# VectorE writes the six copies of a token's row in the second norm, and GpSimd's copies go

## The chip, the cores and the metric

The kernel runs on one core of a Trainium2 chip. The metric is the device time of one launch in microseconds (us). A core has five engines that run their own instruction streams and meet at semaphores: TensorE (PE, its weight loads PEld), VectorE (DVE), ScalarE (ACT), GpSimd (POOL) and SyncE (SP), which here only issues transfers. Transfers (DMAs) are also issued by ScalarE and, as indirect ones, by GpSimd.

## The reference

A transformer block over x of 16 batches x 256 tokens x 256 features, modulated per batch by c (shift, scale and gate for each half):

```python
h = layernorm(x) * (1 + ca) + sa
x = x + ga * attention(h)             # 16 heads of 16, softmax over 256 tokens
h = layernorm(x) * (1 + cb) + sb      # the second norm
x = x + gb * (routed(h) + shared(h))  # 32 experts (96 wide), the 6 best per token, and a shared one
```

The router takes a sigmoid of `h @ gate_w`, keeps the six largest scores of a token and divides them by their sum. The six experts' outputs of a token are added with these weights.

## The kernel before

The program has two blocks. The first does attention, the second norm and the routing, and it scatters the tokens' rows, sorted by expert, into a table in device memory (`xs_scratch`). The second loads that table in blocks of 256 rows, runs the experts, scatters their results and combines them. The second block starts when all engines have left the first.

The first block is a pipeline over the 16 batches. In step t, `body` gets the batches n0 = t+1, n1 = t, n2 = t-1, n3 = t-2, n4 = t-3, n5 = t-4 and n6 = t-5, so that one batch is normed, another projected, two are in attention, n4 gets its second norm, n5 is routed and n6 is scattered. Each engine runs through a step in an order written out by hand; VectorE, TensorE and ScalarE go through 16 slots (h or i from 0 to 15, one for each head).

What matters around the change, for the batch that each stage has in hand:

- **VectorE, slot h.** In each slot it reduces the scores of a head of n2 to a maximum (L676). At h = 6 and 7 it makes x1 of n4 and the moments, and ends with a seed for 1/sqrt (L653). At h = 12 comes the second norm of n4: `modulated` (L659, two instructions into `h2t`), then `shifted` (L666, two instructions from `h2t` to `h2t`). At h = 12 to 15 it goes on with the routing of n5 and writes the places of the rows, `slot_u` (L777). In the next step's h = 0 it takes up the router's exponentials (L711).
- **GpSimd.** At the start of a step: a subtraction for n1 (L375); then for n5 a wait until the scatters of the batch two earlier have landed, a wait for the second norm, two copies of `h2t` into `rows`, each writing the six copies of 128 tokens' rows (L382), and the column of row numbers (L385, L388). Then three scatters of n6 (L352), two subtractions for n1 (L396), Newton's steps for 1/sqrt (L367, L369, after the seed), the first norm of n0 (L405), small copies (L412 to L420), and the other nine scatters of n6 (L352). A scatter is an indirect DMA of 128 rows of 264 numbers.
- **TensorE, slot i.** Scores of n2 twice (L880 for the maximum, L890 for the exponentials); at i = 13 the transposes of `h2t` of n4 (L869), at i = 15 the router's logits (L1008), and at i = 0 of the next step the first scores of the next batch, which wait for `q_st` and `k_st`, loaded by SyncE (L296, L302).
- **SyncE.** In order: x of n0, x4 and modbc of n4, the parts of q and k of n1 to memory, x1 of n4, then `q_st` and `k_st` of n1, and h2 of n4.

`rows` has two halves, chosen by the batch's parity (`n.p`). `xs_stored[p]` counts the landed scatters of a half (16 for each DMA), `n.pair` is n // 2, and `n.done()` is the count after batch n.

Of the kernel before, what the change touches and what calls it, by code (L numbers as in the profile page):

```python
# [107 lines left out]
def attention(nc, x, cT, wmod, wqT, wkT, wvT, woT, bq, bk, bv, bo, spiral, helix, gate_w, h2_dram, x1_dram, modr_dram,  # L108
# [3 lines left out]
    with ctx:  # L112
# [3 lines left out]
        def sem(name):  # L116
# [93 lines left out]
            wk_done rank_ready rb_done rank_used slots_ready  # L210
            cm1_ready cm4_ready x4_loaded x1_stored h2_stored
            modT_ready modT_done modr_stored bc_loaded h2t_half h2t_ready base_set masks_set rows_set
            rows_copied ids_put ids_next pad_set
            pool_apart dve_apart sp_apart""".split()
        s = {n: sem(n) for n in names}
        x_loaded = [sem(f"x_loaded{i}") for i in range(2)]
# [104 lines left out]
        def _(pool):  # L321
# [24 lines left out]
            def scatter(n, tiles):  # L346

                wait_apart(pool, s["slots_ready"], n.done(), s["pool_apart"])
                wait_apart(pool, s["rows_copied"], n.done(TT), s["pool_apart"])
                wait_apart(pool, s["ids_put"], n.done(), s["pool_apart"])  # L350
                for j, k in tiles:
                    g.indirect_dma_start(  # L352
                        out=xs_dram, out_offset=bass.IndirectOffsetOnAxis(ap=slot_u[:, n.p, j, k:k + 1], axis=0),
                        in_=rows[:, n.p, j, k], in_offset=None, bounds_check=E * ER - 1, oob_is_err=False)\
                        .then_inc(xs_stored[n.p], 16)
# [15 lines left out]
            def step(n0, n1, n2, n3, n4, n5, n6, m):  # L371
                if n1:
                    pool.wait_ge(s["h1_ready"], n1.done())
                    ge(pool, s["v_ready"], n1.n)
                    g.tensor_tensor(h1_lo[:], h1[:], h1_hi[:].bitcast(F32), ALU.subtract)\  # L375
                        .then_inc(s["h1_lo_ready"], 1)
                if n5:

                    wait_apart(pool, xs_stored[n5.p], n5.pair * 16 * TT * TOPK, s["pool_apart"])
                    wait_apart(pool, s["h2t_ready"], n5.done(), s["pool_apart"])  # L380
                    for j in range(TT):
                        g.tensor_copy(rows[:, n5.p, j, :, 0:D], h2t[:, j].unsqueeze(1).broadcast_to([P, TOPK, D]))\  # L382
                            .then_inc(s["rows_copied"], 1)
                    wait_apart(pool, s["ids_next"], n5.done(), s["pool_apart"])
                    g.tensor_copy(rows[:, n5.p, :, :, IDC:IDC + 1].bitcast(U32), idf[:].unsqueeze(3))\  # L385
                        .then_inc(s["ids_put"], 1)
                    wait_apart(pool, s["ids_put"], n5.done(), s["pool_apart"])
                    g.tensor_scalar(idf[:], idf[:], float(S * TOPK), None, ALU.add).then_inc(s["ids_next"], 1)  # L388
                if n6:
                    scatter(n6, [(0, k) for k in range(3)])  # L390
                if n1:

                    for i, name in enumerate(("q_evac", "k_evac")):
                        pool.wait_ge(s[name], n1.done())
                        ge(pool, s["qk"[i] + "_stored"], n1.n * 64)
                        g.tensor_tensor(qk_lo[:, i], qk[:, i], qk_hi[:, i].bitcast(F32), ALU.subtract)\  # L396
                            .then_inc(s["qk_split"], 1)
                if n0 or n4:
                    newton(m)
                if n0:  # L400

                    ge(pool, s["zT_ready"], n0.n)
                    wait_apart(pool, s["rstd"], m.done(12), s["pool_apart"])
                    for i in range(TT):
                        ins = g.tensor_scalar(z[:, i], xs[:, n0.p, i], mv[:, i, 0:1], rs[:, i:i + 1],  # L405
                                              ALU.subtract, ALU.mult)
                    ins.then_inc(s["z_ready"], 1)
                if n3:

                    ge(pool, s["mod_done"], 1)  # L410
                    wait_apart(pool, s["h2_ready"], n3.n - 1, s["pool_apart"])
                    g.tensor_copy(cm4[:, n3.p, 0:12], mod[:, bass.ds(n3.n, 1)].rearrange("p a c -> p (a c)"))\  # L412
                        .then_inc(s["cm4_ready"], 1)
                    pool.wait_ge(s["cm4_ready"], n3.done(2, 1))
                    g.tensor_tensor(cm4[:, n3.p, 12:14], cm4[:, n3.p, GATE1:GATE1 + 2], bo_sb[:], ALU.mult)\
                        .then_inc(s["cm4_ready"], 1)
                if n0:
                    ge(pool, s["mod_done"], 1)
                    wait_apart(pool, s["h1_ready"], n0.n - 1, s["pool_apart"])
                    g.tensor_copy(cm1[:, n0.p], mod[:, bass.ds(n0.n, 1)].rearrange("p a c -> p (a c)"))\  # L420
                        .then_inc(s["cm1_ready"], 1)
                if n6:
                    scatter(n6, [(0, k) for k in range(3, TOPK)] + [(1, k) for k in range(TOPK)])
# [126 lines left out]
        def _(dve):  # L550
# [109 lines left out]
                                                 in1=modbc[:, 1], op0=ALU.subtract, op1=ALU.mult)  # L660
                return ins

            def shifted():

                for i in range(TT):
                    ins = v.scalar_tensor_tensor(out=h2t[:, i], in0=h2t[:, i], scalar=rs[:, TT + i:TT + i + 1],  # L666
                                                 in1=modbc[:, 0], op0=ALU.mult, op1=ALU.add)
                return ins

            def reduce(n2, h):  # L670
# [36 lines left out]
            def route(n5, i):  # L707
# [63 lines left out]
                if i == 14:  # L771
                    dve.wait_ge(s["routed"], n5.done(len(ROUTED), ROUTED["place"]))
                    v.tensor_reduce(slot_f[:], place[:].rearrange("p t e k -> p t k e"), axis=AX.X, op=ALU.add)\
                        .then_inc(s["routed"], 1)
                    wait_apart(dve, s["rows_copied"], n5.done(TT), s["dve_apart"])
                    dve.wait_ge(s["routed"], n5.done(len(ROUTED), ROUTED["slotf"]))
                    v.tensor_copy(slot_u[:, n5.p], slot_f[:]).then_inc(s["slots_ready"], 1)  # L777

            def step(n0, n1, n2, n3, n4, n5, n6, m):
                for h in range(H):  # L780
# [36 lines left out]
                    if n4 and h == 12:  # L817
                        dve.wait_ge(s["rstd"], m.done(12))
                        ge(dve, s["z2T_ready"], n4.n)
                        ge(dve, s["rows_copied"], n4.n * TT)  # L820
                        dve.wait_ge(s["bc_loaded"], n4.done(16))
                        modulated().then_inc(s["h2t_half"], 1)
                        wait_apart(dve, s["h2t_half"], n4.done(), s["dve_apart"])
                        shifted().then_inc(s["h2t_ready"], 1)
                    if n3 and h in (14, 15):
                        normalise(n3, 1, h - 14)
                    if n3 and h == 0:
# [9 lines left out]
        def _(pe):  # L837
# [105 lines left out]
            def step(n0, n1, n2, n3, n4, n5, n6, m):  # L943
# [4 lines left out]
                for i in range(H):  # L948
# [48 lines left out]
                            .then_inc(s["rank_ready"], 1)  # L997
                    if n4 and i == 13:
                        pe.wait_ge(s["h2t_ready"], n4.done())
                        transposes(use(2, "h2_ready", n4.done()), h2t).then_inc(s["z2T_ready"], 1)  # L1000
                    if n3 and i == 14:
                        transpose_heads(n3, 1)
                    if n4 and i == 15:
# [551 lines left out]
```

## Time and profile before

| what | us |
|---|---|
| time, median of 3 runs | 1434.07 (1433.93 to 1437.51) |
| the profiled execution | 1440.38, its span 1438.6 |
| attention block, from the span's start | 0 to 831.0 |
| expert block | 831.0 to 1438.6 |
| busy in the span | PE 959.9, PEld 853.3, DVE 882.9, ACT 585.4, POOL 768.8 |

The span is the time from the first to the last instruction. The profile is of one execution, whose own time is 6.3 us above the median. A busy share is an average over stages whose limits differ, so it does not tell which engine a stage waits for. In a timeline row the numbers are the start and the length in us; then come engine, line, operation, output<-input, shapes and count, and in brackets the idle time of the engine before it and what ended that. A DMA_INDIRECT row of POOL is the issue of a transfer, not the transfer. The chain that ended last, followed back from the last instruction, reaches back to 830.9 us, where the expert block begins.

### The profile page before, as it was taken

The page shows a single profiled execution, that of the slowest core. Times are in us where ns is not written, and L with a number is a line of the kernel's source. Part 1 is how long each engine was busy: PE and PEld are TensorE (multiplying, and loading weights), DVE is VectorE, ACT ScalarE, POOL GpSimd, SP SyncE. Part 2 cuts the span into 40 slices and gives each one's busy share as a digit, 9 for nine tenths or more (in the row PEclk, how much of TensorE's full clock was granted, in tenths as well). Part 3 has the DMA queues.
Part 4 walks back from the last instruction along what each step waited for, and adds up shares of the span by engine and source line. Part 5 has one row for each costly group of instructions (what it writes and reads, how often), then busy time and mean ns, then how long its engine had stood idle before and what let it go on. Part 6 is the DMA issues. An engine that isn't in the chain of part 4 may idle for free. (4 is left out here: it accounts for less than half of the span.)

```text
span 1438.6 us, 25703 instructions
## 1 busy us (share of the span) xinstructions
PE 959.9 (67%) x7037; PEld 853.3 (59%) x7037; DVE 882.9 (61%) x2081; ACT 585.4 (41%) x1248; POOL 768.8 (53%) x1057
## 2 busy tenths in 40 slices
PE   4266577676686666787683003889999999946663
PEld 4244466555475555565462003879889988946663
DVE  4134476556576555675454022898777877839998
ACT  2134355433354433454230012666666666622220
POOL 4222234555665555655367600888888888822222
PEclk9567888777878777787565555999999999987775
DMA  5333334345543445444322297445555555366774
GB/s 128 95 98 104 115 107 122 130 145 155 155 135 128 134 146 158 148 137 135 115 94 99 90 331 248 155 148 168 173 186 169 175 182 171 99 219 228 261 275 146
DMA packets 137041, 223.35 MB, mean 155 GB/s; under 512 B 18367, under 2 KB 109673, under 8 KB 132844
## 3 DMA queue, kind: packets, MB, share of 16 engines
q1 hardware_dynamic: 110156, 165.74, 38.0%
q0 software_dynamic: 21408, 51.18, 9.6%
q10 hardware_dynamic: 5376, 5.25, 1.1%
q8 instruction: 43, 0.70, 0.2%
q14 instruction: 58, 0.48, 0.1%
HBM read 130.59 MB, written 98.10 MB: 159 GB/s over the span
## 5 line engine op out<-in xcount | busy, mean ns | idle before, releaser
L1419 PE MATMUL ps_gu<-x_hi,gu_s 128*96 128x256 f32 x1272 | 290.1, 313 | 57.3 <-DVE act L1400 47.2
L676 DVE TENSOR_REDUCE mx<-ps 128x2 f32<-128x512 f32 x256 | 174.4, 683 | 236.4 <-PE ps L880 236.1
L1186 POOL DMA_INDIRECT yk_scratch<-y_sb,ids x254 | 270.2, 1064 | 70.9 <-issue 52.9
L880 PE MATMUL ps<-k_st,q_st 80*128 80x256 f32 x512 | 137.4, 357 | 167.1 <-issue 116.3
L1419 PEld LDWEIGHTS ps_gu<-x_hi,gu_s 128*96 128x96 f32 x1272 | 207.4, 182 | 59.8 <-issue 44.1
L517 ACT ACTIVATE pt<-ps 128x512 f32<-128x512 f32 x256 | 150.3, 598 | 209.2 <-PE ps L890 92.8
L352 POOL DMA_INDIRECT xs_scratch<-rows,slot_u x192 | 191.3, 996 | 71.0 <-issue 70.7
L880 PEld LDWEIGHTS ps<-k_st,q_st 80*128 80x128 f32 x512 | 97.7, 236 | 190.0 <-issue 176.4
L1419 PE MATMUL ps_gu<-x_lo,gu_s 128*96 128x256 f32 x636 | 192.8, 303 | 0.0
L890 PE MATMUL ps<-q_st,k_st 80*128 80x256 f32 x512 | 132.8, 348 | 30.6 <-DMA q_st<-max_scratch 25.0
L1433 PE MATMUL ps_x<-ident,xin 128*128 128x128 f32 x508 | 82.1, 285 | 82.7 <-DMA xin<-xs_scratch 69.2
L890 PEld LDWEIGHTS ps<-q_st,k_st 80*128 80x128 f32 x512 | 96.3, 233 | 55.3 <-DMA q_st<-max_scratch 25.5
L1419 PE MATMUL ps_y<-wd_s,a_hi 96*128 96x256 f32 x636 | 120.1, 284 | 5.1 <-DVE a_lo L1403 3.9
L375 POOL TENSOR_TENSOR h_lo<-h,h_hi 128x512 fp32r<-128x512 f32 x16 | 20.4, 1274 | 190.0 <-ACT h_hi L440 190.0
L1336 DVE CAST gu_s<-wres 128x768 fp32r x127 | 75.8, 597 | 74.2 <-PE ps_gu L1419 64.1
L1419 PEld LDWEIGHTS ps_gu<-x_lo,gu_s 128*96 128x96 f32 x636 | 116.1, 183 | 0.0
L1433 PEld LDWEIGHTS ps_x<-ident,xin 128*128 128x128 f32 x508 | 57.3, 144 | 94.9 <-DMA xin<-xs_scratch 77.9
L1419 PEld LDWEIGHTS ps_y<-wd_s,a_hi 96*128 96x128 f32 x636 | 100.4, 194 | 5.5 <-DVE a_lo L1403 4.1
L1341 DVE TENSOR_TENSOR x_lo<-ps_x,x_hi 128x512 fp32r<-128x512 f32 x127 | 85.8, 676 | 28.7 <-ACT x_hi L1227 28.5
L1419 PE MATMUL ps_y<-wd_s,a_lo 96*128 96x256 f32 x318 | 89.2, 281 | 0.0
L530 ACT ACTIVATE nmx<-ps_m 4x256 fp32r<-4x256 f32 x64 | 23.6, 369 | 159.2 <-PE ps_m L913 159.2
L1227 ACT ACTIVATE x_hi<-ps_x 128x512 fp32r<-128x512 f32 x127 | 74.6, 587 | 33.6 <-PE ps_x L1433 33.6
(192 smaller groups left out, 2194.6 us busy)
## 6 DMA issues: line engine op xcount, KB each, us to landing
xin<-xs_scratch SPq DMA_DIRECT2D x127, 264.0 KB
wres<-yk_scratch SPq DMA_DIRECT2D x16, 1536.0 KB, 6.8
q_st<-qk_scratch SPq DMA_DIRECT2D x64, 256.0 KB
k_st<-qk_scratch SPq DMA_DIRECT2D x64, 256.0 KB
xs_scratch<-padt SPq DMA_DIRECT2D x33, 264.0 KB, 2.6
qk_scratch<-qk_hi SPq DMA_DIRECT2D x64, 128.0 KB
qk_scratch<-qk_lo SPq DMA_DIRECT2D x64, 128.0 KB
wres<-in_wall SPq DMA_DIRECT2D x1, 5120.0 KB, 27.4
```

What stands on the lines that cost most here:

```text
L352: g.indirect_dma_start(out=xs_dram, out_offset=bass.IndirectOffsetOnAxis(ap=slot_u[:, n.p, j, k:k + 1], axis=0), in_=rows[:, n.p, j, k], i ...
L517: a.activation(pt[:, h % 8], ps2[h % 2][:], ACT.Exp).then_inc(s["probs"], 1)
L530: a.activation(nmx[:, g, 0], ps_m[MAX_BANK[g]][0:HG].rearrange("p a c -> p (a c)")[:, 0:S], ACT.Copy, scale=-1.0).then_inc(s["nmx_hi"], 1)
L676: v.tensor_reduce(mx[:, :, h], ps1[h % 2][:], axis=AX.X, op=ALU.max).then_inc(s["max_done"], 1)
L880: ins = t.matmul(ps1[h % 2][:, i], q_st[0:STACK, n.p, h, i * P:(i + 1) * P], k_st[0:STACK, n.p, h], start=True, stop=True)
L890: ins = t.matmul(ps2[h % 2][:, i], k_st[0:STACK, n.p, h, i * P:(i + 1) * P], q_st[0:STACK, n.p, h], start=True, stop=True)
L1186: g.indirect_dma_start(out=yk_dram, out_offset=bass.IndirectOffsetOnAxis(ap=ids[:, c % IB, i:i + 1], axis=0), in_=y_sb[:, c % YB, i], in_o ...
L1227: a.activation(x_hi[:, j % 2], ps_x[j % 2][:], ACT.Copy).then_inc(s["xhi_done"], 1)
L1336: v.tensor_copy(gu_s[:, j % 2], expert(e)[:, :, 0:GU]).then_inc(s["gucp_done"], 1)
L1341: v.tensor_tensor(x_lo[:, j % 2], ps_x[j % 2][:], x_hi[:, j % 2].bitcast(F32), ALU.subtract)\
L1419: ins = t.matmul(out, a, b, start=start and i == 0, stop=stop and i == len(terms) - 1)
L1433: ins = t.transpose(ps_x[j % 2][:, k, i * P:(i + 1) * P], xin[:, j % XB, i, k * P:(k + 1) * P], ident[:])
```

## The change

`shifted` writes its result straight into `rows`: it reads each token's 256 numbers six times (a broadcast of `h2t` and of the shift) and writes the six copies, 1536 elements a partition and instruction, still two instructions. GpSimd's two copies go, and with them the semaphore `rows_copied`; GpSimd's scatters wait for the norm (`h2t_ready`) instead. The wait until the earlier scatters of the same half of `rows` have landed now stands in VectorE's stream too, ahead of `shifted`. TensorE transposes the first of the six copies in place of `h2t`. GpSimd still writes the column of row numbers.

```diff
--- before.py
+++ after.py
@@ -210,7 +210,7 @@
             wk_done rank_ready rb_done rank_used slots_ready
             cm1_ready cm4_ready x4_loaded x1_stored h2_stored
             modT_ready modT_done modr_stored bc_loaded h2t_half h2t_ready base_set masks_set rows_set
-            rows_copied ids_put ids_next pad_set
+            ids_put ids_next pad_set
             pool_apart dve_apart sp_apart""".split()
         s = {n: sem(n) for n in names}
         x_loaded = [sem(f"x_loaded{i}") for i in range(2)]
@@ -346,7 +346,7 @@
             def scatter(n, tiles):
 
                 wait_apart(pool, s["slots_ready"], n.done(), s["pool_apart"])
-                wait_apart(pool, s["rows_copied"], n.done(TT), s["pool_apart"])
+                wait_apart(pool, s["h2t_ready"], n.done(), s["pool_apart"])
                 wait_apart(pool, s["ids_put"], n.done(), s["pool_apart"])
                 for j, k in tiles:
                     g.indirect_dma_start(
@@ -377,10 +377,6 @@
                 if n5:
 
                     wait_apart(pool, xs_stored[n5.p], n5.pair * 16 * TT * TOPK, s["pool_apart"])
-                    wait_apart(pool, s["h2t_ready"], n5.done(), s["pool_apart"])
-                    for j in range(TT):
-                        g.tensor_copy(rows[:, n5.p, j, :, 0:D], h2t[:, j].unsqueeze(1).broadcast_to([P, TOPK, D]))\
-                            .then_inc(s["rows_copied"], 1)
                     wait_apart(pool, s["ids_next"], n5.done(), s["pool_apart"])
                     g.tensor_copy(rows[:, n5.p, :, :, IDC:IDC + 1].bitcast(U32), idf[:].unsqueeze(3))\
                         .then_inc(s["ids_put"], 1)
@@ -660,11 +656,14 @@
                                                  in1=modbc[:, 1], op0=ALU.subtract, op1=ALU.mult)
                 return ins
 
-            def shifted():
+            def shifted(n4):
 
                 for i in range(TT):
-                    ins = v.scalar_tensor_tensor(out=h2t[:, i], in0=h2t[:, i], scalar=rs[:, TT + i:TT + i + 1],
-                                                 in1=modbc[:, 0], op0=ALU.mult, op1=ALU.add)
+                    ins = v.scalar_tensor_tensor(out=rows[:, n4.p, i, :, 0:D],
+                                                 in0=h2t[:, i].unsqueeze(1).broadcast_to([P, TOPK, D]),
+                                                 scalar=rs[:, TT + i:TT + i + 1],
+                                                 in1=modbc[:, 0].unsqueeze(1).broadcast_to([P, TOPK, D]),
+                                                 op0=ALU.mult, op1=ALU.add)
                 return ins
 
             def reduce(n2, h):
@@ -772,7 +771,7 @@
                     dve.wait_ge(s["routed"], n5.done(len(ROUTED), ROUTED["place"]))
                     v.tensor_reduce(slot_f[:], place[:].rearrange("p t e k -> p t k e"), axis=AX.X, op=ALU.add)\
                         .then_inc(s["routed"], 1)
-                    wait_apart(dve, s["rows_copied"], n5.done(TT), s["dve_apart"])
+                    wait_apart(dve, s["ids_put"], n5.done(), s["dve_apart"])
                     dve.wait_ge(s["routed"], n5.done(len(ROUTED), ROUTED["slotf"]))
                     v.tensor_copy(slot_u[:, n5.p], slot_f[:]).then_inc(s["slots_ready"], 1)
 
@@ -817,11 +816,12 @@
                     if n4 and h == 12:
                         dve.wait_ge(s["rstd"], m.done(12))
                         ge(dve, s["z2T_ready"], n4.n)
-                        ge(dve, s["rows_copied"], n4.n * TT)
+                        ge(dve, s["rows_set"], 2)
                         dve.wait_ge(s["bc_loaded"], n4.done(16))
                         modulated().then_inc(s["h2t_half"], 1)
                         wait_apart(dve, s["h2t_half"], n4.done(), s["dve_apart"])
-                        shifted().then_inc(s["h2t_ready"], 1)
+                        wait_apart(dve, xs_stored[n4.p], n4.pair * 16 * TT * TOPK, s["dve_apart"])
+                        shifted(n4).then_inc(s["h2t_ready"], 1)
                     if n3 and h in (14, 15):
                         normalise(n3, 1, h - 14)
                     if n3 and h == 0:
@@ -997,7 +997,7 @@
                             .then_inc(s["rank_ready"], 1)
                     if n4 and i == 13:
                         pe.wait_ge(s["h2t_ready"], n4.done())
-                        transposes(use(2, "h2_ready", n4.done()), h2t).then_inc(s["z2T_ready"], 1)
+                        transposes(use(2, "h2_ready", n4.done()), rows[:, n4.p, :, 0]).then_inc(s["z2T_ready"], 1)
                     if n3 and i == 14:
                         transpose_heads(n3, 1)
                     if n4 and i == 15:
```

## Rows read from the trace of the kernel before

**Rows 1.** timeline, VectorE, middle step (columns: start us, us, engine, line, ...)
```profile
445.03 1.99 DVE L732 TENSOR_TENSOR eq<-iota,top_f 128x192 f32<-128x192 f32 x2
...
458.44 0.15 DVE L653 TENSOR_SCALAR rs<-nt 128x4 int32<-128x4 int32 x1
...
465.07 0.87 DVE L659 SCALAR_TENSOR_TENSOR h2t<-x,mv,modbc 128x256 f32<-128x256 f32 x2
...
466.08 0.88 DVE L666 SCALAR_TENSOR_TENSOR h2t<-h2t,rs,modbc 128x256 f32<-128x256 f32 x2
...
472.41 0.17 DVE L777 CAST slot_u<-slot_f 128x12 uint32<-128x12 f32 x1
...
475.19 0.20 DVE L711 TENSOR_SCALAR sc<-g_exp 128x64 f32<-128x64 f32 x1 [2.61 <-ACT g_exp L452]
...
483.50 0.69 DVE L676 TENSOR_REDUCE mx<-ps 128x2 f32<-128x512 f32 x1 [8.11 <-PE ps L880]
```

**Rows 2.** timeline, GpSimd, the same step
```profile
445.21 3.13 POOL L382 COPY rows<-h2t 128x1536 f32<-128x1536 f32 x2
...
458.77 0.20 POOL L367 TENSOR_TENSOR nt<-rs 128x4 f32<-128x4 f32 x1 [0.28 <-DVE rs L653]
...
467.37 1.10 POOL L352 DMA_INDIRECT xs_scratch<-rows,slot_u  x1 [0.36 <-issue]
...
477.90 0.97 POOL L352 DMA_INDIRECT xs_scratch<-rows,slot_u  x1 [0.30 <-issue]
```

**Rows 3.** timeline, TensorE, the end of that step
```profile
471.28 1.07 PE L904 MATMUL ps_o<-pt,v_aug 128*32 128x256 f32 x16
...
482.56 0.79 PE L880 MATMUL ps<-k_st,q_st 80*128 80x256 f32 x2 [10.21 <-DMA k_st<-qk_scratch]
```

**Rows 4.** groups by line, VectorE (name, shape, xcount, busy us, mean ns, idle before)
```profile
L666 DVE SCALAR_TENSOR_TENSOR h2t<-h2t,rs,modbc 128x256 f32<-128x256 f32 x32 | 14.2, 483 | 1.7 <-DVE h2t L659 0.5
...
L813 DVE TENSOR_TENSOR v_aug<-ps_m,bv_row 128x256 f32<-128x256 f32 x32 | 12.1, 419 | 13.8 <-PE ps_m L854 8.2 <-PE ps_o L904 5.5
...
L796 DVE TENSOR_TENSOR x<-ps_m,x 128x512 f32<-128x512 f32 x16 | 11.0, 690 | 14.0 <-DMA x<-in_x 8.2 <-PE ps_m L869 5.7
...
L1388 DVE SCALAR_TENSOR_TENSOR wres<-wres,wk_all 128x256 f32<-128x256 f32 x160 | 71.8, 490 | 2.8
...
L1388 DVE SCALAR_TENSOR_TENSOR wres<-wres,wk_all,ps_y 128x256 f32<-128x256 f32 x32 | 13.8, 470 | 0.0
```

**Rows 5.** timeline, GpSimd, last steps of the attention stage
```profile
698.24 2.87 POOL L382 COPY rows<-h2t 128x1536 f32<-128x1536 f32 x2 [7.87 <-DMA xs_scratch<-rows,slot_u]
...
736.98 2.87 POOL L382 COPY rows<-h2t 128x1536 f32<-128x1536 f32 x2 [3.62 <-DMA xs_scratch<-rows,slot_u]
...
763.16 2.87 POOL L382 COPY rows<-h2t 128x1536 f32<-128x1536 f32 x2 [1.51 <-DMA xs_scratch<-rows,slot_u]
...
821.09 0.97 POOL L352 DMA_INDIRECT xs_scratch<-rows,slot_u  x1 [0.30 <-issue]
```

**Rows 6.** timeline, VectorE, the same stretch
```profile
700.32 0.69 DVE L676 TENSOR_REDUCE mx<-ps 128x2 f32<-128x512 f32 x1 [9.15 <-PE ps L880]
...
727.44 0.88 DVE L666 SCALAR_TENSOR_TENSOR h2t<-h2t,rs,modbc 128x256 f32<-128x256 f32 x2
...
745.70 0.17 DVE L653 TENSOR_SCALAR rs<-nt 128x4 int32<-128x4 int32 x1
...
750.26 0.93 DVE L666 SCALAR_TENSOR_TENSOR h2t<-h2t,rs,modbc 128x256 f32<-128x256 f32 x2
...
757.60 0.62 DVE L732 TENSOR_TENSOR eq<-iota,top_f 128x192 f32<-128x192 f32 x2
...
766.29 0.19 DVE L653 TENSOR_SCALAR rs<-nt 128x4 int32<-128x4 int32 x1
...
775.05 0.88 DVE L666 SCALAR_TENSOR_TENSOR h2t<-h2t,rs,modbc 128x256 f32<-128x256 f32 x2
...
777.89 0.17 DVE L777 CAST slot_u<-slot_f 128x12 uint32<-128x12 f32 x1
```

## The prediction

> **What bounds the kernel now.** The attention stage sets the first 831 us and the expert stage can't begin before it ends, so a time that the attention stage gains or loses moves all that follows one for one. The chain that ended last begins only at 830.9 us and tells nothing of the stage that is changed. I therefore read, in this order: the rows of VectorE in one middle step, those of GpSimd in the same step, who ended TensorE's wait at its end, the groups by line for durations, and then the last steps, where the pipeline drains.
>
> In the middle step VectorE ends the rsqrt seed at 458.59, makes the two passes of the second norm at 465.07 to 466.96, writes the slots until 472.58, takes up the routing of the next step at 475.19, and then waits 8.11 us for the next step's first reduce, at 483.50 [rows 1]. GpSimd copies early in the step (3.13 us), gets the seed at 458.77, and issues nine of the step's twelve scatters from 467.37 to 478.87 (477.90 + 0.97) [rows 2]. TensorE finishes the step at 472.35 and waits 10.21 us, until 482.56, for the load of the next k_st [rows 3]. So no engine is the bound at the end of a step: a transfer is, and VectorE and TensorE have about 8 to 10 us of slack there. Up to the seed, the step is a chain that runs through VectorE, TensorE and ScalarE.
>
> **The change, part by part.** *The wait moves, and it moves a step earlier.* This is the part that decides. The copies by GpSimd for batch n came one step after the norm of batch n, and they waited for the scatters of batch n-2, which use the same half of `rows`. Now the norm itself writes `rows`, in the step where batch n is n4. Batch n-2 is then n6, the batch whose last nine scatters GpSimd issues after Newton in that very step. So VectorE, at h == 12, waits for scatters that are not yet issued when it gets there: it is ready at 466.08, the ninth scatter ends at 478.87 [rows 1, 2]. This holds for batches 2 to 15: 14 waits. It is no deadlock, since nothing that GpSimd does up to the ninth scatter needs VectorE beyond the seed at h == 7.
>
> The end of a scatter's row is not its landing. The last steps, where GpSimd did wait for landings, show 1.51, 3.62 and 7.87 us after the ninth scatter [rows 5]. In a middle step the transfers of q_st and k_st run beside the scatters and are done by 482.56, 3.7 us after the ninth [rows 3]. I take 2.3 us, between 1.51 and 3.7, and keep 7.87 for a rival.
>
> *The pass itself.* It grows from 256 to 1536 elements. Two operations with a tensor operand of 256 and 512 elements, 419 and 690 ns, give 1.06 ns for each further element [rows 4], so one instruction takes 483 + 1280 x 1.06 = 1840 ns, and the pair, overlapping a little, 3.65 us in place of 0.88. Lower bound, all but the slope hidden: 3.3 us. Upper bound from rows: two separate instructions at 483/256 ns an element, 2.9 us each, 5.8. The value near the slope is taken since the same slope fits operations of both sizes.
> The Trainium skill (Vector Engine (DVE) Microarchitecture Reference, section "Points that are easy to get wrong") says that a scalar_tensor_tensor with two sources in SBUF that aren't bf16 runs at half throughput, which speaks against this change. The rows with the same 256 elements show 490 ns with both sources in SBUF and 470 with one in PSUM [rows 4]: no halving. By the rows the pair costs 3.65 us; by that rule about 6.9, a rival below.
>
> *What is queued behind the wait.* On VectorE: the negated maximum, the weights, the reduces of h = 13 to 15, the slots. TensorE waits for the pass at i == 13 (the transposes of h2t), then ScalarE for h2, then the logits. After the pass the step still has its tail to run. Before, it took 5.6 us from the end of the pass to the slots, with TensorE's last matmul 5.4 us after it [rows 1, 3]; with the next scores (0.8 us) the next first reduce can start 6.2 us after the pass, since k_st has long landed. Upper bound: 8.4 us, if the wait for g_exp (475.19) stays as it was [rows 1].
>
> *A middle step after.* From the seed: 20.28 us to the end of the ninth scatter (458.59 to 478.87), 2.3 landing, 3.65 pass, 6.2 tail = 32.4 us to the next first reduce. Before: 483.50 - 458.59 = 24.9. That is +7.5 us.
>
> *What comes back.* The copies gone, GpSimd frees 3.1 us early in the step, but Newton stays tied to the seed, which GpSimd already waited for (0.28 us) [rows 2]: nothing for its own sake. Two things may shorten the way to the seed: the pair of compares at 445.03 took 1.99 us beside a copy, 0.62 us where GpSimd was not copying [rows 1, 6]; and the x4 load, which VectorE awaited for 8.2 us in 16 times [rows 4], can start in an empty queue. Both could be worth 0 to 1.9 us; since much of that is in front of other waits I take 0.7. So a middle step costs +6.8, and the ten steps of batches 2 to 11 cost 68 us. Bounds of one: 1.51 landing, 3.3 pass, 1.9 back give +4.5; 3.7 landing, 5.8 pass, 8.4 tail, nothing back give +13.3.
>
> *The last steps.* Batch 12: the ninth scatter ended at 698.24 - 7.87 = 690.37; 2.3 + 3.65 + 6.2 lead to 702.5, against a first reduce at 700.32 [rows 5, 6]; with part of the late landing, +3.5. Batch 13: its landing at 736.98 or somewhat before, plus 3.65, ends the pass at about 739, against 728.32; GpSimd's later work in this step does not matter, and of 10.7 us about 10 go on to the next seed. Batch 14: seed at 745.87, landing at 763.16, pass until 766.8 in place of 751.19 [rows 5, 6]. Then 15.3 us to the next seed (751.19 to 766.48), less about 1.0 for a small operation that a copy held up, is 781.1. Batch 15 repeats 745.87 to 766.8, 20.9 us: pass until 802.0. The slots of batch 14 follow 2.1 us later (775.93 to 778.06), then 24 scatters of 1.27 us (0.97 + 0.30 [rows 5]), 30.9 us with their start: they end at 835, against 822.06. That is +13. Together 26.5 (bounds 18 and 40).
>
> *Setup and the expert stage* stay; the first two batches have nothing to wait for, and their 2.8 us of longer pass lie in the 8 us before the reduce.
>
> *Sum.* 68 + 26.5 = 95 us. The profiled execution took 1440.4 (span 1438.6) and becomes 1535. The median of the runs shown is 6.3 us less, 1434.07, so I predict 1529.
>
> **The rivals.** *Late landings everywhere.* If the ninth scatter lands as late as the 7.87 us of one row [rows 5], each of ten steps pays 5.6 more: 1585. For it: that row, and heavy loads beside the scatters. Against it: TensorE's k_st is in by 3.7 us in the middle step. 7%.
> *Half swallowed.* The next step, no longer behind its loads, runs to its seed some 3 us faster, and landings take 1.5: about +3.5 a step, with the last steps 1434 + 35 + 22 = 1491 us. 12%.
> *Half rate in the pass.* Each element of the long pass takes two of the slope's 1.06 ns, 3.25 us more in each of 14 steps, +45: 1575. The equal 490 and 470 ns speak against it [rows 4]. 4%. This is what the rule named above (the Trainium skill, Vector Engine (DVE) Microarchitecture Reference) would do here.
> *Faster.* The wait costs nothing, because the scatters of batch n-2 have landed when the pass is due. Then the pass's 2.8 us lie in the 8.11 us of slack, the compares gain up to 1.4 us in 16 steps, and the drain loses its copies: 1405 to 1434 us. It decides at the point where the ninth scatter lands ahead of the pass; by the rows it lies 13 to 15 us behind [rows 1, 2]. 3% faster, 1% no change.
>
> **How the numbers follow.** My forecast has the remaining 73%, with its own range 1500 to 1560. 1490 to 1570 takes in the middle of the bounds above and the upper half of the swallowed case, and leaves out some 2 in 10. Runs of this kernel differ by some 0.25%, so 0.3% (4 us) is what a measurement can tell from no change: faster 3%, within 4 us 1%, slower 96%.
>
> **What would show it.** In the changed profile the long pass of VectorE should show an idle time in front of it of some 14 us, ended by the scatters' DMA, 14 times. The pass should be about 1.84 us per instruction. Middle steps should be some 7 us longer, the wait of 8.11 us for the next scores should be gone, and that of TensorE for k_st with it; instead TensorE should wait for the pass ahead of the transposes. GpSimd should end its last scatter near 917 us, and the expert stage should be as long as before. I am wrong if the idle time ahead of the pass is a few us (then the scatters are issued earlier than I think), if the pass is far from 1.84 us, or if the steps lengthen by less than the sum of waits because the way to the seed shrinks.

## The result, and the profile after

The changed kernel takes 1573.09 us (median of 4 runs, 1564.58 to 1582.31) against 1434.0 us before: ratio 1.0965, 95% interval 1.0895 to 1.1035. It is slower, as forecast, but by 139 us in place of 95, and so 3 us above the range. The profiled execution took 1582.31 us; its span and the groups of the page that answer to the question are these (behind the first bar stand a group's busy time and the mean ns of one instruction, behind the second the idle time before it and what ended that):

```profile
span 1580.6 us, 25655 instructions
...
PE 955.5 (60%) x7037; PEld 849.5 (54%) x7037; DVE 897.7 (57%) x2081; ACT 582.8 (37%) x1248; POOL 731.8 (46%) x1025
...
L869 PE MATMUL ps_m<-ident,rows 128*128 128x128 f32 x64 | 17.8, 433 | 305.9 <-DVE rows L662 305.9
...
L675 DVE TENSOR_REDUCE mx<-ps 128x2 f32<-128x512 f32 x256 | 174.6, 683 | 166.0 <-PE ps L880 165.7
...
L662 DVE SCALAR_TENSOR_TENSOR rows<-h2t,rs,modbc 128x1536 f32<-128x1536 f32 x32 | 56.7, 1815 | 242.9 <-DMA xs_scratch<-rows,slot_u 242.8
```

VectorE is busy only 15 us longer, and GpSimd 37 us less. What is new is idle time: VectorE stands 242.8 us in front of the long pass (L662) until scatters have landed, in 14 waits of 17.3 us on average, and TensorE stands 305.9 us in front of the transposes until the pass is done.

The counterpart of the middle step of [rows 1] is 55 us long. VectorE in it, from the seed at 513.27 to the first reduce of the next step at 551.88:

```profile
513.27 0.17 DVE L649 TENSOR_SCALAR rs<-nt 128x4 int32<-128x4 int32 x1
...
520.30 0.88 DVE L655 SCALAR_TENSOR_TENSOR h2t<-x,mv,modbc 128x256 f32<-128x256 f32 x2
...
540.31 3.55 DVE L662 SCALAR_TENSOR_TENSOR rows<-h2t,rs,modbc 128x1536 f32<-128x1536 f32 x2 [19.13 <-DMA xs_scratch<-rows,slot_u]
...
550.35 0.20 DVE L710 TENSOR_SCALAR sc<-g_exp 128x64 f32<-128x64 f32 x1 [0.88 <-ACT g_exp L448]
551.88 0.69 DVE L675 TENSOR_REDUCE mx<-ps 128x2 f32<-128x512 f32 x1 [1.33 <-PE ps L880]
```

GpSimd in the same step, as in [rows 2]; the last row is the ninth scatter:

```profile
513.28 1.30 POOL L392 TENSOR_TENSOR qk_lo<-qk,qk_hi 128x512 fp32r<-128x512 f32 x1 [1.41 <-ACT qk_hi L436]
514.54 0.20 POOL L367 TENSOR_TENSOR nt<-rs 128x4 f32<-128x4 f32 x1
...
533.99 0.97 POOL L352 DMA_INDIRECT xs_scratch<-rows,slot_u  x1 [0.30 <-issue]
```

TensorE after the pass, as in [rows 3]:

```profile
543.91 1.12 PE L869 MATMUL ps_m<-ident,rows 128*128 128x128 f32 x4 [22.70 <-DVE rows L662]
...
547.38 1.75 PE L1008 MATMUL ps_m<-gw,h 128*128 128x32 f32 x8
549.06 1.94 PE L904 MATMUL ps_o<-pt,v_aug 128*32 128x256 f32 x16
...
554.45 0.79 PE L890 MATMUL ps<-q_st,k_st 80*128 80x256 f32 x2 [0.59 <-DMA q_st<-max_scratch]
```

The pass waits 19.13 us, and when it is ready at 540.31 the ninth scatter's issue has been over for 5.35 us (534.96). VectorE's 8.11 us of slack before the reduce [rows 1] are down to 1.33, and TensorE's wait of 10.21 us for `k_st` [rows 3] is gone. The same matmuls of L904 that took 1.07 us [rows 3] take 1.94 here. The windows of this step tell why (columns: stretch, its length, busy time of PE, PEld, DVE, ACT and POOL with counts, granted clock, DMA share, GB/s):

```profile
538.00:540.00 2.00, 0.00 (x0) 0.00 (x0) 0.00 (x0) 0.00 (x0) 0.00 (x0) 0.50 0.14 46
...
548.00:550.00 2.00, 2.00 (x18) 1.48 (x21) 1.44 (x5) 0.41 (x1) 0.00 (x0) 0.50 0.92 253
...
558.00:560.00 2.00, 2.00 (x18) 1.28 (x11) 1.67 (x5) 0.00 (x0) 1.31 (x2) 0.84 0.01 2
```

After its idle time TensorE works at a granted clock of 0.50, the lower of its two levels (1.2 in place of 2.4 GHz), until about 558. In the idle stretch something moves 46 GB/s at a DMA share of 0.14, some 2 of 16 engines: the loads of `k_st`, as the run with small loads below shows.

In the step of batch 12 the landing is still late, 6.47 us after the ninth scatter. In the last three steps, those of batches 13 to 15, it is short (1.56 to 1.58 us), and so are VectorE's waits, as these two of its rows show:

```profile
853.05 3.54 DVE L662 SCALAR_TENSOR_TENSOR rows<-h2t,rs,modbc 128x1536 f32<-128x1536 f32 x2 [10.97 <-DMA xs_scratch<-rows,slot_u]
...
926.35 3.55 DVE L662 SCALAR_TENSOR_TENSOR rows<-h2t,rs,modbc 128x1536 f32<-128x1536 f32 x2 [12.72 <-DMA xs_scratch<-rows,slot_u]
```

GpSimd's last scatter, which answers to the row at 821.09 in [rows 5]:

```profile
962.29 0.97 POOL L352 DMA_INDIRECT xs_scratch<-rows,slot_u  x1 [0.31 <-issue]
```

From the ends of the seeds in both profiles: the seed of batch 2 comes 0.9 us earlier than before, the ten steps from there to batch 12 take 544.9 us in place of 432.1 (+112.8, 11.3 a step), the step after that (batch 12's) +6.4, the next +10.0, and the rest up to the last scatter +12.9. Together that is 141.2 us, all of it in the attention stage; the expert stage takes 608 us in both.

### The profile page after: what moved, and what is told of

The parts are those of the page before. It is cut to its first block and busy times, and to the rows that moved or that the text cites. A ratio compares the mean times of both kernels' runs of the same rounds, so it can differ in the third digit from the quotient of the medians.

```text
span 1580.6 us, 25655 instructions
## 1 busy us (share of the span) xinstructions
PE 955.5 (60%) x7037; PEld 849.5 (54%) x7037; DVE 897.7 (57%) x2081; ACT 582.8 (37%) x1248; POOL 731.8 (46%) x1025
## 5 line engine op out<-in xcount | busy, mean ns | idle before, releaser
L1419 PE MATMUL ps_gu<-x_hi,gu_s 128*96 128x256 f32 x1272 | 286.2, 310 | 58.0 <-DVE act L1400 49.2
L869 PE MATMUL ps_m<-ident,rows 128*128 128x128 f32 x64 | 17.8, 433 | 305.9 <-DVE rows L662 305.9
L662 DVE SCALAR_TENSOR_TENSOR rows<-h2t,rs,modbc 128x1536 f32<-128x1536 f32 x32 | 56.7, 1815 | 242.9 <-DMA xs_scratch<-rows,slot_u 242.8
L869 PEld LDWEIGHTS ps_m<-ident,rows 128*128 128x128 f32 x64 | 11.4, 216 | 309.0 <-DVE rows L662 309.0
L1341 DVE TENSOR_TENSOR x_lo<-ps_x,x_hi 128x512 fp32r<-128x512 f32 x127 | 86.0, 677 | 29.3 <-ACT x_hi L1227 28.6
```

The lines of the kernel that those rows point to most:

```text
L662: ins = v.scalar_tensor_tensor(out=rows[:, n4.p, i, :, 0:D], in0=h2t[:, i].unsqueeze(1).broadcast_to([P, TOPK, D]), scalar=rs[:, TT + i:TT ...
L1341: v.tensor_tensor(x_lo[:, j % 2], ps_x[j % 2][:], x_hi[:, j % 2].bitcast(F32), ALU.subtract)\
L1419: ins = t.matmul(out, a, b, start=start and i == 0, stop=stop and i == len(terms) - 1)
```

## The experiments

All times are beside runs of the kernel before (1433 to 1434 us) on the same chip.

**The wait alone.** The kernel before, with only the new wait put ahead of its short second pass; GpSimd still copies.

```diff
+                        wait_apart(dve, xs_stored[n4.p], n4.pair * 16 * TT * TOPK, s["dve_apart"])
                         shifted().then_inc(s["h2t_ready"], 1)
```

> The kernel before with one line added: VectorE waits at h == 12, ahead of the short second pass, until the scatters of batch n4-2 have landed. The short pass and GpSimd's copies stay. Theory A (the wait for scatters of the same step decides): the changed kernel less the 2.7 us of longer pass in each of 14 steps, plus up to 1.5 us of compares that run beside a copy: 1540 to 1570 us. Theory B (the long pass decides): 1434 to 1460 us.

1554.53 us, ratio 1.0846 (1.0801 to 1.0892). The group of the second pass in it, and its pair of compares:

```profile
L666 DVE SCALAR_TENSOR_TENSOR h2t<-h2t,rs,modbc 128x256 f32<-128x256 f32 x32 | 14.1, 481 | 238.6 <-DMA xs_scratch<-rows,slot_u 238.6
...
L732 DVE TENSOR_TENSOR eq<-iota,top_f 128x192 f32<-128x192 f32 x32 | 29.3, 955 | 0.0
```

A pass as short as before, with nearly the same idle time in front of it: 121 of the 139 us come with the wait. The other 18 come with the copies by VectorE in place of GpSimd's.

**The long pass alone.** The kernel before, with a second, long pass of 2 x 1536 elements beside the short one, into a tile that nobody reads, and no new wait on a transfer (a semaphore orders the writes to that tile; room for it was made by sharing the memory of a tile that is used in the setup only).

```diff
             def shifted(n4):
                 for i in range(TT):
+                    wait_apart(dve, s["six_set"], n4.n * TT + i, s["dve_apart"])
+                    v.scalar_tensor_tensor(out=six[:], in0=x1[:, i].unsqueeze(1).broadcast_to([P, TOPK, D]),
+                                           scalar=rs[:, TT + i:TT + i + 1],
+                                           in1=modbc[:, 0].unsqueeze(1).broadcast_to([P, TOPK, D]),
+                                           op0=ALU.mult, op1=ALU.add).then_inc(s["six_set"], 1)
```

> The kernel before, with a long pass of two instructions of 1536 elements on VectorE at h == 12 on top of the short one, ahead of it, into a tile that nobody reads; no wait for scatters, GpSimd's copies stay. It adds 3.6 us a step, more than the change's 2.7. Theory A: the 8 us that VectorE waits for the next scores hide it in the middle steps, 1434 to 1450 us. Theory B: 16 x 3.6 = 57 us or more, 1490 us and up.

1441.86 us, ratio 1.0059 (1.0033 to 1.0084).

```profile
L668 DVE SCALAR_TENSOR_TENSOR six<-x,rs,modbc 128x1536 f32<-128x1536 f32 x32 | 58.4, 1825 | 4.7 <-DVE h2t L660 2.8 <-DVE six L668 1.4
```

58.4 us of additional work cost 8: the pass hides in the slack ahead of the first reduce, as long as that slack is there. The idle time of VectorE's reduces for the scores falls from 236.4 us in the kernel before to 194.6 here.

**The loads of `k_st` on more engines, in the kernel after.** Each load of 32 partitions, a broadcast of 2 x 16 rows, is split into two loads of 16.

```diff
-        STACK_LOADS = 16 * (2 * len(PART_ROWS) + 1)
+        STACK_LOADS = 16 * (3 * len(PART_ROWS) + 1)
...
-                            sp.dma_start(k_st[r0:r0 + 2 * DH, n1.p, heads].bitcast(F32),
-                                         k_part.unsqueeze(0).broadcast_to([2, DH, 8 * S]))\
-                                .then_inc(stacked[n1.p][half], 16)
+                            for c in range(2):
+                                sp.dma_start(k_st[r0 + c * DH:r0 + (c + 1) * DH, n1.p, heads].bitcast(F32), k_part)\
+                                    .then_inc(stacked[n1.p][half], 16)
```

> The changed kernel, with each load of k_st (32 partitions, a broadcast of 16 rows to two places) written as two loads of 16 partitions. The traces show about 2 of 16 DMA engines busy (share 0.12 to 0.14) long after the loads are issued. Theory A1 (scatters land 5.3 us after the ninth because k_st's loads sit on two DMA engines): the landing falls to 1.6 to 2.5 us, 14 x 3 us less, 1510 to 1540 us. Theory A2 (scatters land that late by themselves): landing 5.3 us, 1560 to 1580 us.

1497.9 us, ratio 1.0481 (1.0425 to 1.0536): 75 us below the kernel after, more than expected, since the first steps gain as well (the first of the sixteen seeds ends 28 us earlier). The landing is 2.8 us on average in the middle steps, shorter than 5.3 but longer than the 1.6 to 2.5 expected, and not as short as in the last steps. The run shows two kinds of middle steps. VectorE's passes and the first reduces behind them, one of each kind:

```profile
432.83 3.55 DVE L662 SCALAR_TENSOR_TENSOR rows<-h2t,rs,modbc 128x1536 f32<-128x1536 f32 x2 [16.27 <-DMA xs_scratch<-rows,slot_u]
...
442.39 0.69 DVE L675 TENSOR_REDUCE mx<-ps 128x2 f32<-128x512 f32 x1 [0.28 <-PE ps L880]
...
481.05 3.55 DVE L662 SCALAR_TENSOR_TENSOR rows<-h2t,rs,modbc 128x1536 f32<-128x1536 f32 x2 [16.68 <-DMA xs_scratch<-rows,slot_u]
...
492.62 0.69 DVE L675 TENSOR_REDUCE mx<-ps 128x2 f32<-128x512 f32 x1 [1.87 <-PE ps L880]
```

TensorE's L904 behind the same two passes:

```profile
440.85 1.07 PE L904 MATMUL ps_o<-pt,v_aug 128*32 128x256 f32 x16
...
489.81 1.94 PE L904 MATMUL ps_o<-pt,v_aug 128*32 128x256 f32 x16
```

The windows in which these two stand (columns as above, the clock third from the end):

```profile
440.00:442.00 2.00, 2.00 (x26) 1.38 (x26) 1.97 (x7) 0.82 (x2) 0.00 (x0) 1.00 0.84 251
...
490.00:492.00 2.00, 2.00 (x17) 0.73 (x12) 0.37 (x3) 0.22 (x1) 0.00 (x0) 0.50 0.65 238
```

From the end of the pass to the first reduce it is 6.0 us (442.39 - 436.38) with the clock back at 1.00, and 8.0 us (492.62 - 484.60) at 0.50.

**The loads of `k_st` made small, in the kernel after.** From batch 2 on each load fetches one of its eight heads.

```diff
+                            part = 8 if isinstance(n1.n, int) and n1.n < 2 else 1
+                            heads = slice(half * 8, half * 8 + part)
...
-                                         k_part.unsqueeze(0).broadcast_to([2, DH, 8 * S]))\
+                                         k_part.unsqueeze(0).broadcast_to([2, DH, part * S]))\
```

> The changed kernel, where from batch 2 on each load of k_st fetches one of its eight heads (32 KB in place of 256 KB); the other seven keep the keys of an earlier batch, so seven of eight heads of attention aren't those of the reference. Instructions, waits and issues stay the same. Theory A1, the nine scatters land 5.3 us after the last issue in a middle step because their packets queue behind the loads of k_st: with those nearly gone the landing falls to 1.5 to 2.2 us, as in the last steps (1.57), the idle time ahead of the pass from 17 to 14 us, and ten steps save at least 33 us: 1500 to 1545. Rival: the landing is late for a reason of its own in a middle step (the loads of q_st, or other engines' work), stays above 4 us, and the time at 1555 to 1580.

1492.64 us, ratio 1.044 (1.0409 to 1.0472), below the range expected, since the first steps gain here too (the seed of batch 2 ends 33 us earlier). One middle step (the lines of this kernel are 2 higher), GpSimd's ninth scatter:

```profile
519.73 0.97 POOL L354 DMA_INDIRECT xs_scratch<-rows,slot_u  x1 [0.31 <-issue]
```

VectorE's pass behind it:

```profile
522.30 3.55 DVE L664 SCALAR_TENSOR_TENSOR rows<-h2t,rs,modbc 128x1536 f32<-128x1536 f32 x2 [15.33 <-DMA xs_scratch<-rows,slot_u]
```

The window that begins with the landing, where the kernel after still shows a DMA share of 0.11 to 0.14 (columns as above):

```profile
522.00:524.00 2.00, 0.00 (x0) 0.00 (x0) 1.70 (x1) 0.00 (x0) 0.00 (x0) 0.50 0.00 0
```

The landing is 1.60 us (522.30 - 520.70), and 1.60 to 1.62 in all ten middle steps. So the scatters land late because the loads of `k_st` move at the same time: with those small it is as in the last steps (1.57). A middle step takes 49.1 us in place of 54.5, which is 3.7 from the landing and 1.7 from elsewhere.

**TensorE kept busy while it waits: 165 short matmuls.** Their results are overwritten, in the kernel after, batches 2 to 12.

```diff
+                            for _ in range(165):
+                                t.matmul(bank[:, 0], w_hi[:, 0, 0, 0:P], w_hi[:, 0, 0], start=True, stop=True)
                         pe.wait_ge(s["h2t_ready"], n4.done())
```

> The changed kernel with 165 matmuls whose result is overwritten, put into TensorE's stream ahead of its wait for the long pass (batches 2 to 12), so that TensorE has work while VectorE waits. Theory A3 (after the wait TensorE runs at half the granted clock for some 15 us, and that lengthens the rest of the step from 6.2 to 8.0 us and the way to the next seed): the granted clock stays 1.0, 2 to 4 us less in each of 11 steps, 1530 to 1555 us. If the clock has no part in it: 1565 to 1582 us.

1593.01 us, ratio 1.1113 (1.107 to 1.1156): neither theory's number. The added matmuls ended 3.20 us ahead of the pass, after which the clock was 0.50 again, and TensorE got a new idle time at the end of every second step, where the loop jumps back:

```profile
549.66 0.66 PE L869 MATMUL ps_m<-ident,rows 128*128 128x128 f32 x4 [3.20 <-DVE rows L662]
...
563.15 0.79 PE L880 MATMUL ps<-k_st,q_st 80*128 80x256 f32 x2 [6.69 <-issue]
```

"issue" means that it waited for nothing that the profile shows. The DMA queue for instructions moved 83 packets (1.36 MB) in this run and 43 (0.70 MB) in the kernel after, so the loading of code is a likely cause, not a shown one. The run decides nothing about the clock.

**The same with 27 long matmuls** of 128x512 f32, so that far fewer instructions are added.

```diff
+                            for _ in range(27):
+                                t.matmul(bank[:].rearrange("p a c -> p (a c)"), w_hi[:, 0, 0, 0:P].bitcast(F32),
+                                         w_hi[:, 0].rearrange("p k n -> p (k n)").bitcast(F32), start=True, stop=True)
                         pe.wait_ge(s["h2t_ready"], n4.done())
```

> The changed kernel with 27 matmuls of 128x512 f32, whose results are overwritten, in front of TensorE's wait for the second norm (batches 2 to 12), so that TensorE is busy through most of the 22.7 us that it waits there. They are about a sixth as many instructions as in the run with 165. Theory A3, the tail after the pass is longer than predicted because TensorE comes back at a granted clock of 0.50: the clock stays near 1.00, the matmuls of the logits take about 0.97 us again and those of L904 about 1.07, the next first reduce of VectorE begins about 6.0 us after the pass instead of 8.0, and eleven steps save about 20 us: 1545 to 1560. Rival: the tail is long for another reason, the matmuls are at full clock and the reduce still begins 7.5 us or more after the pass: 1565 to 1585. If the matmuls end several us before the pass and the clock has fallen again by then, the run decides nothing.

1573.11 us, ratio 1.0998 (1.0959 to 1.1037), which is the time of the kernel after. TensorE in the step whose pass ends at 540.37:

```profile
540.47 0.62 PE L869 MATMUL ps_m<-ident,rows 128*128 128x128 f32 x4
...
543.72 1.07 PE L904 MATMUL ps_o<-pt,v_aug 128*32 128x256 f32 x16
...
550.64 0.79 PE L890 MATMUL ps<-q_st,k_st 80*128 80x256 f32 x2 [2.85 <-DMA q_st<-max_scratch]
```

Here the matmuls were in time, and the clock was 1.00 from 524 to 546. L904 takes 1.07 us, and the first reduce begins at 547.06, 6.7 us after the pass (6.4 to 6.9 in nine of the ten middle steps) where the kernel after has 8.0. So far theory A3 holds: it is the clock that makes that stretch long. But its time is a miss. TensorE now runs into a wait of 2.85 us for the maxima of the last heads, which ScalarE sends through memory into `q_st` (`max_scratch`); the clock falls to 0.50 during it, and the way to the next seed grows from 16.7 us in the step shown above to 17.7. A middle step is 54.0 us instead of 54.5.

The maxima come back 10.3 us after the pass here (550.64 - 540.37) and 10.6 in the kernel after (554.45 - 543.86): the same trip, which the slow matmuls had covered. The loads of `k_st` make it long too. ScalarE's rows in the kernel after, the store, the load that waits for it to land, and ScalarE's idle time:

```profile
544.21 0.25 ACTq L533 DMA_DIRECT2D max_scratch<-nmx  x1
...
549.18 0.24 ACTq L540 DMA_DIRECT2D q_st<-max_scratch  x1
549.59 0.60 ACT L513 ACTIVATE pt<-ps 128x512 f32<-128x512 f32 x1 [3.08 <-DMA max_scratch<-nmx]
```

and the same two issues in the kernel after with the split loads:

```profile
436.73 0.25 ACTq L533 DMA_DIRECT2D max_scratch<-nmx  x1
...
438.52 0.26 ACTq L540 DMA_DIRECT2D q_st<-max_scratch  x1
```

4.97 us from the store to the load, against 1.79. Behind the pass it is 4.7 to 5.4 us in all middle steps of the kernel after, and 1.78 or 1.79 in those of the runs with split and with small loads.

**The split of the loads in the kernel before.** The edit is that of the run with the split loads above.

> The kernel before with the same split of k_st's loads. If the 10 us that TensorE waits for k_st at the end of a step are those two DMA engines, the wait goes and a middle step falls from 43.6 to 36 to 38 us, where GpSimd's order becomes the bound: 1330 to 1370 us. If not, 1434 us.

1336.4 us, ratio 0.9333 (0.9291 to 0.9375). TensorE's wait for the loads is nearly gone (3.6 us, and 42.0 in the kernel before, where another 116.3 stand under "issue"), and the one for the maxima is now the larger one (25.0 us in the kernel before):

```profile
L890 PE MATMUL ps<-q_st,k_st 80*128 80x256 f32 x512 | 134.8, 352 | 67.8 <-DMA q_st<-max_scratch 59.6
...
L880 PE MATMUL ps<-k_st,q_st 80*128 80x256 f32 x512 | 137.8, 359 | 33.7 <-issue 27.3 <-DMA k_st<-qk_scratch 3.6 <-DVE mx L676 2.8
```

**GpSimd's copies made nearly empty, in the kernel before.**

```diff
-                        g.tensor_copy(rows[:, n5.p, j, :, 0:D], h2t[:, j].unsqueeze(1).broadcast_to([P, TOPK, D]))\
+                        g.tensor_copy(rows[:, n5.p, j, :, 0:1], h2t[:, j, 0:1].unsqueeze(1).broadcast_to([P, TOPK, 1]))\
```

> The kernel before, GpSimd's two copies cut to one feature in 256 (the experts' rows hold zeros elsewhere, so the routed part of the output is left out); all waits stay. It shows what GpSimd's copies cost. Theory A: they lie beside other work; VectorE's compares lose up to 1.4 us of delay, and the last steps 2.9 us each: 1415 to 1434 us. If the copies held the steps up, 3 us in each of 16: 1385 us.

1426.17 us, ratio 0.995 (0.9923 to 0.9976). The compares take 398 ns on average (955 beside copies, in the run with the wait alone). A pair of copies takes GpSimd 0.59 us here and 3.13 in the kernel before, and what that gives there is 7 us, half a per cent.

```profile
L732 DVE TENSOR_TENSOR eq<-iota,top_f 128x192 f32<-128x192 f32 x32 | 11.5, 398 | 0.0
```

**The copies by VectorE, but late.** The kernel before, its short pass kept; VectorE copies `h2t` into `rows` a step later, at h = 11, when the earlier scatters have landed, and GpSimd's copies go.

```diff
+                    if n5 and h == 11:
...
+                        wait_apart(dve, xs_stored[n5.p], n5.pair * 16 * TT * TOPK, s["dve_apart"])
...
+                        for j in range(TT):
+                            v.tensor_copy(rows[:, n5.p, j, :, 0:D], h2t[:, j].unsqueeze(1).broadcast_to([P, TOPK, D]))\
+                                .then_inc(s["rows_copied"], 1)
```

> GpSimd's copies go as in the change, but the short pass stays at h == 12, and VectorE makes the six copies one step later, at h == 11 of the step in which the batch is n5, as two plain copies; the scatters of the half of rows have long landed by then. Theory A (place of the wait decides, not that VectorE copies): no idle time in front of the copies, 1415 to 1440 us. Theory B (VectorE's additional work decides): 1450 us or more.

1421.85 us, ratio 0.9918 (0.9884 to 0.9951). The wait has shrunk to 4.3 us in all:

```profile
L818 DVE COPY rows<-h2t 128x1536 f32<-128x1536 f32 x32 | 30.0, 979 | 4.3 <-DMA xs_scratch<-rows,slot_u 4.3
```

So VectorE can do the copies with a small gain, 0.8 per cent; what costs is the step in which it must do them.

**Late copies and split loads together.**

> The late copies together with the split of k_st's loads. If both do what is expected of them alone, GpSimd, which bounds a step once k_st is early, has 3 us less to do in each: 1290 to 1340 us, below the split alone.

1333.84 us, ratio 0.9293 (0.9234 to 0.9351): the best of the runs, but not to be told from the split alone, below which it was expected. The wait for the maxima is 54.9 us here; whether it swallows what the late copies give was not tried.

## Why the prediction was wrong

The direction and the mechanism were right: VectorE waits 14 times for scatters that GpSimd issues later in the same step, and the run with the wait alone shows that this is 121 of 139 us. The failed step is the sum of a middle step: 6.8 us were forecast and 11.3 came, ten times. That is inside the forecast's own bounds for one step, 4.5 to 13.3, of which its range took only the middle. The term that failed most is the landing of the scatters, put at 2.3 us where 5.3 came, on bounds that did not hold. The terms, with the step shown above beside them and the mean of the ten steps where it tells more:

- *Seed to the end of the ninth scatter, 20.28: mis-sized, 21.5* (534.96 - 513.44). The subtraction L392, behind ScalarE's L436, now runs on GpSimd from 513.28, just when the seed comes, so that Newton begins 1.1 us after the seed (514.54) and not 0.2 us [rows 2].
- *Landing, 2.3: mis-sized, 5.3.* It was bounded by 1.51 and by the 3.7 us after which the step's loads were taken to be in [rows 3, 5]. Neither was a bound for a middle step. TensorE's wait until 482.56 is for the loads of the first eight heads, half of `k_st`; in the kernel before, the DMA share of 0.11 to 0.14 that the small loads take away goes on in most windows until 495, 16 us after the ninth scatter. Two of these windows:

```profile
484.00:486.00 2.00, 2.00 (x11) 2.00 (x11) 1.73 (x6) 1.09 (x3) 0.00 (x0) 0.50 0.12 49
...
492.00:494.00 2.00, 1.96 (x17) 1.94 (x18) 1.39 (x5) 1.46 (x4) 0.90 (x4) 1.00 0.12 51
```

And the rows with 1.51 and 3.62 come from steps that load no `k_st` (the last of its loads is issued at 683.32); only the one with 7.87 has such loads beside it. In both kernels the first of a step's loads is issued 6.2 and 7.1 us after the seed (464.79 and 520.51), so they did not move far with the change; what is new is that the step waits for a landing beside them. The small loads bring it to 1.60, the last steps to 1.57. The rival with late landings everywhere named the cause, heavy loads beside the scatters, and overstated the size (7.87).
- *Pass, 3.65: right, 3.55.* From 483 to 1815 ns for 1280 further elements is 1.04 ns each, against 1.06 by the slope. The Trainium skill's half rate (Vector Engine (DVE) Microarchitecture Reference, section "Points that are easy to get wrong") is not what this trace shows: the rival at half rate is refuted, though its 1575 us came near the result for another reason.
- *Tail, 6.2: mis-sized, 8.0.* The durations were read in a step where TensorE had been idle for 1.36 us only and its granted clock, 0.50 from 467 to 470, was at 1.00 from 471 to 473; here it comes from 22.70 us of idling, and the clock stays at 0.50 through the whole tail. With TensorE kept busy the same stretch is 6.7. Behind it, though, stands the trip of the maxima, which ends 10.3 to 10.6 us after the pass at either clock, so that curing the clock alone gained nothing. The two windows of the kernel before:

```profile
468.00:470.00 2.00, 2.00 (x11) 2.00 (x11) 1.10 (x4) 1.42 (x3) 1.45 (x2) 0.50 1.05 211
470.00:472.00 2.00, 2.00 (x28) 1.66 (x26) 2.00 (x7) 0.00 (x0) 1.64 (x2) 0.94 0.84 224
```

- *Give-back, 0.7: mis-sized, 2.3.* From the first reduce to the next seed it took 18.6 us on average before, 17.4 with the wait alone and 16.3 after. So 1.2 came with the wait itself and 1.1 without the copies; the compares at 502.30 in this profile take 0.62 us, against 1.99 [rows 1].

By the means: 21.5 + 5.3 + 3.55 + 7.8 = 38.2 us from the seed to the first reduce, against 24.6 before; +13.6, less 2.3, is 11.3.

The last steps came to 29.3 us, with 26.5 forecast: +10.0 for batch 13 (about 10) and +12.9 for the rest (13) were sized well, since their landings are the 1.5 us read from [rows 5] and no `k_st` is loaded there. Batch 12's step, the last one beside such loads, was missed as the middle ones were: +6.4 in place of 3.5, with a landing of 6.47 us in place of 2.3. In that step the landing is late with split loads too (6.69), and 3.40 with small ones, so `k_st` is not the whole cause there. What the forecast named as signs came as it said, with other sizes: an idle time ahead of the pass of 17.3 us in place of 14, 14 times, TensorE's wait for `k_st` replaced by one for the pass, the expert stage unchanged, and the last scatter at 963 in place of 917.

What stays open: which part of the 75 us of the split loads in the kernel after is landing, maxima or first steps, beyond the numbers given; and what the clock is worth once the maxima are early. In the run with the split loads, the four middle steps with the clock back at 1.00 end their next seed 20.2 to 20.5 us after the pass, and the six at 0.50 21.9 to 23.1 us; but that compares steps and is not an experiment on the clock. Why the clock comes back sooner in some steps than in others is open too.

## What to carry to other kernels

When an instruction takes over a buffer from an engine that worked a stage later, ask which batch held that buffer and whether its last reader has even been issued when the new writer arrives; here moving the same copies one step later turned +139 us into -11. Take the landing of a transfer from a step with the same loads beside it, and don't read the end of one wait as the end of a stage's loads: it tells only of the loads that this wait counts, and the DMA share behind it tells of the rest. Don't carry durations over to an engine that the change lets idle for long; here it came back slow. Before crediting the cure of one late item, look for what is nearly as late behind it.

## What the hardware showed that was not expected

- **A load on two engines.** While only `k_st` is loaded, the DMA share is 0.11 to 0.14 (2 of 16 engines is 0.125) at 45 to 57 GB/s. With each load split in two without the broadcast dimension, the kernel before takes 97 us less. The Trainium skill (DMA: Bandwidth & Descriptors, section "Why a DMA increments its semaphore by 16 and not by 1") says that a transfer uses the largest number of engines, up to 16, that divides the slowest dimension of both its sides; with a broadcast dimension of 2 in front that is 2, and the trace agrees (a share of 0.11 to 0.14).
- **Such a load delays other transfers.** The landing of the scatters is 5.3 us beside it and 1.6 with the loads made small, and a small store of the maxima takes 5.0 us until the load behind it, against 1.8, though the mean DMA share was only 0.11 to 0.14 from 536 to 546. That they queue on the same engines fits this and is not shown, since the windows give no share of single engines.
- **The clock after an idle stretch.** After 22.70 us without work TensorE was granted 0.50 for about 15 us, from 543 to 558, while its windows show it busy for most of that; in other steps of the same kind (split loads) it was back at 1.00 some 4 us after the pass (from 440, pass until 436.38).
- **A longer loop body can cost at the jump back.** 165 added matmuls a step brought 6.4 to 7.8 us of "issue" in front of the first instruction of every second step; with 27 long ones no middle step has such a row, and the queue for instructions moved 44 packets in place of 83.
